# Second layer of a two-layer graph network: each batch of scatter matmuls ends with four bfloat16 streams of 512 columns under zero weights

### What is the reference?

```python
h = jnp.maximum(_layernorm(x), 0.0)
x = x + _L0_gnn_ref(h, edge_index, edge_attr_16, ...)     # first layer
h = jnp.maximum(_layernorm(x), 0.0)
# second layer, _L1_gnn_ref
row = jnp.concatenate([src, arange(N)]); col = jnp.concatenate([dst, arange(N)])
deg = jax.ops.segment_sum(ones, col, N)
dis = jnp.where(deg > 0, jax.lax.rsqrt(deg), 0.0)
msgs = (h @ W)[row] * (dis[row] * dis[col])[:, None]
out = jax.ops.segment_sum(msgs, col, N) + b
return x + out
```

### What does the change do?

After the eight steps of each batch TensorE streams 512 bfloat16 columns four times against a weight block of zeros, accumulating into the bank of the batch's last step; so zeros are added to the bank. The moving operand is the first 256 float32 columns of the batch's own one-hot matrices, read as 512 bfloat16 values. The signal `batches_done` now comes from the last stream. `nothing` is an existing block of zeros, `hot_rows[:, 0:256].bitcast(BF16)`.

```diff
@@ -1338,6 +1338,10 @@
                                              onehot[:, r * OH + k * P:r * OH + (k + 1) * P],
                                              msgs[:, bass.ds(of[k], D)],
                                              start=False, stop=True, skip_group_check=True)
+                        bank = (to[BATCH - 1] // 512) * 512
+                        for _ in range(4):
+                            last = pe.matmul(acc[:, bass.ds(bank, 512)], nothing[:, 0:P], onehot[:, r * OH:r * OH + 256].bitcast(BF16), start=False, stop=True,
+                                             skip_group_check=True)
                         last.then_inc(batches_done, 1)
```

### What did one profiled run look like?

The page is one execution under the profiler, slowest core; times in us unless marked ns, Lnnn a source line. Parts: engine busy times, 40 slices in busy tenths (PEclk is TensorE's granted clock), DMA queues, the critical chain, the costliest instruction groups (busy, mean ns, idle before and its releaser), DMA issues. The chain is left out here.

```text
span 2539.3 us, 34386 instructions
## 1 busy us (share of the span) xinstructions
PE 1414.7 (56%) x7037; PEld 1105.0 (44%) x7039; DVE 1538.5 (61%) x4553; ACT 1082.6 (43%) x2797; POOL 1779.2 (70%) x1592
## 2 busy tenths in 40 slices
PE   1323416244251624425305888787864579999998
PEld 0222304133230413313202444444443579999998
DVE  5456474655747465474635999999963244555555
ACT  1433324243332424333105777777730123444444
POOL 6778787877878787785087777777727777777600
PEclk9666757667675766766656888878875555555555
DMA  6322312232231323111005777766635356788875
GB/s 86 98 68 73 88 35 78 63 95 68 71 83 39 78 63 94 44 46 27 15 17 163 213 220 213 213 208 210 205 133 88 70 112 149 169 179 185 187 162 114
DMA packets 445813, 287.07 MB, mean 113 GB/s; under 512 B 363297, under 2 KB 394383, under 8 KB 445681
## 3 DMA queue, kind: packets, MB, share of 16 engines
q1 hardware_dynamic: 388455, 237.18, 34.1%
q0 software_dynamic: 50496, 48.42, 9.5%
q10 hardware_dynamic: 6730, 0.21, 0.6%
HBM read 172.85 MB, written 116.72 MB: 114 GB/s over the span
## 5 line engine op out<-in xcount | busy, mean ns | idle before, releaser
L579 POOL DMA_INDIRECT work<-in_x,idx_stage x784 | 932.6, 1190 | 250.1 <-issue 237.9
L423 POOL DMA_INDIRECT agg<-rec,row_i x392 | 441.1, 1125 | 205.8 <-issue 118.5
L1337 PE MATMUL ps<-rec,work 128*128 x2368 | 523.0, 423 | 106.1 <-POOLq L1260 73.8
L1337 PEld LDWEIGHTS ps<-rec,work 128*128 128x128 f32 x2368 | 510.6, 332 | 119.3 <-issue 119.1
L1264 POOL DMA_INDIRECT rec<-vt,edge_tab x392 | 391.5, 999 | 120.2 <-issue 114.1
L728 PE MATMUL ps<-ident,work 128*128 128x128 f32 x392 | 89.8, 399 | 571.2 <-ACT work L620 571.2
L1367 DVE TENSOR_TENSOR work<-ps,norm_x 128x1024 f32<-128x1024 f32 x152 | 186.0, 1224 | 251.1 <-PE ps L1337 244.6
L620 ACT ACTIVATE work<-work,small 128x64 f32<-128x64 f32 x784 | 265.8, 426 | 144.8 <-DVE small L841 144.8
L728 PEld LDWEIGHTS ps<-ident,work 128*128 128x128 f32 x392 | 69.4, 206 | 582.2 <-ACT work L620 582.1
L1287 ACT ACTIVATE ps<-ps,rec 128x64 f32<-128x64 f32 x784 | 168.9, 303 | 297.0 <-PE ps L1337 291.6
L686 ACT ACTIVATE work<-work,nw 128x64 f32<-128x64 f32 x588 | 199.9, 429 | 89.4 <-DMA work<-in_x 57.3
(11 more groups left out here) (216 smaller groups left out, 2286.6 us busy)
## 6 DMA issues: line engine op xcount, KB each, us to landing
work<-in_x SPq DMA_DIRECT2D x98, 512.0 KB, 4.2
agg<-work SPq DMA_DIRECT2D x49, 520.0 KB
work<-agg SPq DMA_DIRECT2D x49, 520.0 KB, 4.2
x1t<-work SPq DMA_DIRECT2D x49, 512.0 KB, 5.1
vt<-work SPq DMA_DIRECT2D x49, 512.0 KB, 6.5
work<-vt SPq DMA_DIRECT2D x98, 256.0 KB, 3.7
work<-x1t SPq DMA_DIRECT2D x98, 256.0 KB, 2.9
out_x<-work SPq DMA_DIRECT2D x97, 256.0 KB, 2.9
```

What stands on the lines that cost most here:

```text
L423: pool.indirect_dma_start(agg, bass.IndirectOffsetOnAxis(ap=row_i[:, a:a + 1].bitcast(U32), axis=0), rec[:, a, 0:ROW], None, bounds_check= ...
L579: pool.indirect_dma_start(xg[s][:, a:a + D], None, x, bass.IndirectOffsetOnAxis(ap=idx_stage[s][:, i:i + 1].bitcast(U32), axis=0), bounds_ ...
L1337: last = pe.matmul(acc[:, bass.ds(to[k], D)], onehot[:, r * OH + k * P:r * OH + (k + 1) * P], msgs[:, bass.ds(of[k], D)], start=False, sto ...
```

### How long did it take before?

| what | value |
|---|---|
| median of 2 runs | 2535.53 us (2535.36 to 2535.71) |
| the profiled execution's own time | 2541.1 us |
| its span in the profile | 2539.3 us |
| TensorE matmul busy | 1414.7 us (56%) |
| VectorE busy | 1538.5 us (61%) |
| ScalarE busy | 1082.6 us (43%) |
| GpSimd busy | 1779.2 us (70%) |
| mean granted clock of TensorE | 0.653 of full speed |

### What happened to the run time?

Slower: a run takes 1.4% more time than it did.

With the four streams the kernel takes 2571.51 us (median of 2 runs, 2564.47 to 2578.55) against 2535.53 us before: 1.0138 of it, 95% interval 1.009 to 1.0186. It is 36 us slower. The profiled execution has a span of 2576.7 us.

The account below looks back on a forecast made before the run. With a raised clock, gathers bind until about 2,250 us, then some 65 TensorE batches of about 2.8 us take 180 us, ending near 2,430; transfers, VectorE and TensorE's sequencer lift it to 2,480 us, range 2,440 to 2,745.

Parts of the forecast that it names:

- What bounds the stage: Second layer: gathers pace it from about 1,890 us; TensorE sets the end from about 2,100 us, 93 to 95% busy.
- loop overhead: Second layer, each batch: added to 1.75 us of passes and 0.85 us of streams, 2.6 us, making about 2.8.
- three things that would hold the time above 2,430 us: Second layer: transfers at 0.84 DMA share, VectorE's 1.22 + 0.69 us a batch and TensorE's sequencer; forecast taken as 2,480 us.
- The clock rises: TensorE, second layer: streams, a third of the cold batch, more likely than not raise the granted clock from 0.50.
- The clock holds: TensorE, second layer: once raised, the clock more likely than not stays up, a batch costing about 2.8 instead of 3.65 us.
- the prediction's other side: Second layer: clock stays 0.50 or falls back, batch 5.3 us, about 2,740 us; slower by over 2% had chance 0.40.
- a clock up half of the time: TensorE, second layer: the case between a held clock and a low one, giving about 2,580 us.
- The other limits: Second layer: DMA transfers, VectorE's work and TensorE's sequencer keep the end above 2,430 us; 2,480 us taken.
- The gathers: Second layer: 392 at 0.999 us and gaps, 512 us together; at the higher clock they bind until about 2,250 us.
- some 65 batches: Second layer, after the gathers stop binding at about 2,250 us: these follow in 180 us, an end near 2,430.

### Why was the prediction wrong?

The forecast was 2,480 us, faster with a chance of 0.46; the kernel became 36 us slower, though still inside the stated range.

**Main cause.** At the higher clock that the four streams of 512 columns a batch bring, TensorE's own sequencer (which loads the run-time addresses and hands out the matmuls) sets the pace of a batch, at about 3.4 us, and about 1.3 us more before every fourth, when the matmuls and streams need only 2.6 to 2.7 us. From 2,120 us on the 65 batches that ran whole at the high clock came 3.87 us apart on average, no better than the 3.7 us of the kernel before; that is the gain gone. And after the gaps that this leaves the clock falls back: 20 batches of 110 ran whole at 1.2 GHz with their streams, 5.1 us apart; that is the loss. With the sixteen registers of a batch cut to one and fixed columns, streams unchanged, batches started 2.6 to 2.7 us apart and the time fell from 2571.5 to 2494.3 us. With eight streams, which filled the gaps with work, the clock stayed at 1.00 from 2,186 us to the end of the batches and the time was 2547.1 us.

**What bounds the stage: right for the kernel before, but only just.** TensorE's matmuls set the end, at 94 to 95% busy. Behind that stood a second bound almost as near: about 1.1 us of issue before every fourth batch. With one register a batch and no streams the kernel ran at 100% busy and took 2508.5 us, 28 less than before. The prediction added this issue as "loop overhead" to a batch of 2.6 us and got 2.8. That is the step that failed: the issue was not a constant on top of the work, it was the visible end of a sequencer nearly as long as the work. A sequencer's time hidden behind 3.42 us of matmuls comes into view when these shrink to 2.7. Where the prediction had 2.8 us a batch, the mean distance of all batches from 2,120 us on was 4.05 us, and a tenth of those that began at the high clock came within 3.3 us.

The trace already held this: register loads of 1.10 us, three waits of 0.75 us together and eight addresses of 0.133 us make 2.9 us. With what lies between these pieces the sequencer took 3.1 us from one load to the next in the kernel before, and 3.3 us with the streams, wherever the load took its usual 1.1 us. At each fourth batch the loop's branch and a load of eight more registers (0.59 us at least, 1.07 and 1.27 us in two turns near 2,420 and 2,454 us) come on top. The prediction named TensorE's sequencer among three things that would hold the time above 2,430 us, but allowed all of them 50 us together. The Trainium skill, Advanced Engine Details and Errata, Clock Domains, states that TensorE's sequencer runs at 1.2 GHz while the array runs at up to 2.4 GHz. The trace agrees that the sequencer's work didn't shrink with the array's higher clock: the 16-register load has a median of 1.11 us in the kernel before, at 0.50 throughout this stage, and 1.11 us in the one with streams, and one step's addresses take 0.133 us in both.

**The clock rises: right.** From about 2,070 us on it was mostly up, 0.78 to 0.90 in the windows; with four streams of 32 columns it stayed at 0.50 and the kernel took 2548.1 us, so the columns did it, not four more instructions.

**The clock holds: wrong.** From 2,120 us on it was up for 300 us and down for about 157. Apart from the one at the very end it fell 17 times, each time within 5 us after the start of an idle stretch of TensorE of 1.6 to 2.4 us, and each time the stretch was the one that the sequencer leaves before every fourth batch. Three such stretches, of 1.7 to 2.0 us, had no fall behind them, so a gap of this length isn't enough by itself, and what else decides stays open. With eight streams only two falls came in this stretch before the end, both before 2,200 us, after idle stretches of 1.7 and 1.3 us. With one register a batch and four streams ten falls came after idle stretches of 1.2 to 4.0 us, although the register work was gone. So gaps and falls go together, whoever makes the gap; that the gaps cause the falls is the likely reading but isn't shown by itself, since eight streams also change what TensorE does in a batch. A batch at the low clock took 5.17 us, as the prediction's other side had it (5.3). Its estimate for a clock up half of the time, 2,580 us, came closest to what was measured, but in part by luck: from 2,010 us on the clock was up for 60% of the time, which between the prediction's 2,430 and 2,740 us gives about 2,555, and the batches at the high clock were 1 us longer than its 2.8 us.

**How the 36 us add up.** With eight streams and a clock down for only some 7 us from 2,120 us on the loss was 10 us; the other 25 or so come with the stretches at the low clock, which that run hardly had. This split is worked out from two kernels, not measured by itself.

**The other limits: right in kind.** Relieved of its sequencer, the kernel with streams reached 2494.3 us, not the 2,440 to 2,480 expected: ScalarE's seeds then waited 131 us for their rows, and VectorE's adds 128 us for ScalarE; without the streams the seeds waited 103 us too, yet TensorE was 100% busy. The last 47 batches took 161 us with streams and 160 without (one register in both). So even relieved of the register work the streams were worth only 14 us. With them TensorE waited for a one-hot 19 times, 21 us in all, 46% of the chain that ended last was output stores, and the clock was down for 86 us; how much each of these cost isn't parted.

**The gathers: right.** 392 at 997 ns, over soon after 2400 us as before. The prediction left some 65 batches for after 2,250 us; 77 were left there with the four streams, and 72 with one register.

### What carries over to other kernels?

Before paying for a higher clock, ask what else takes as long as the work that it speeds up: sum the engine's sequencer (register loads, register waits, run-time addresses) over one turn of the loop, since here it didn't shrink with the array's clock and was hidden only while the work was longer. A small "issue" that returned once per loop turn was the sign that this sum was close. Dummy work to raise a clock isn't free: here four streams left gaps and a clock that came and went, and eight, which filled the gaps, still ended 0.4% slower than none. Only with the register work cut did the four streams gain, and then 14 us.

### What did the runs show of the hardware?

- A busy TensorE alone didn't raise the clock here: at 97% busy with 64-column float32 passes and 32-column streams it stayed at 0.50, and at 100% busy with the passes alone too. With four streams of 512 columns a row of batches with hardly a gap, 5.2 to 5.4 us apart, still ran at 0.50 from about 2,012 to 2,071 us before the first long rise; with eight the clock was 0.74 already in 1900 to 2000 us and 0.86 in the next 100.
- A load of 16 registers on TensorE's sequencer took 1.10 us, and 1.6 to 2.0 us in part of the batches, in the kernel before as in the changed one. What makes it longer stays open. A load of eight took 0.59 us (median), of one 0.30 us.
- Sixteen 64-column float32 passes took 3.4 us at the low clock and 1.73 us at the high one when they followed without a gap; four streams of 512 columns 1.71 and 0.86 us.
